# Grouped attention: how the row maxima and the outputs are turned, and when the next stage's weights are loaded

### What is the reference?

```python
k = (x @ Wk.T).reshape(b, s, N_KV, HEAD_DIM).transpose(0, 2, 1, 3)
...
qg = q.reshape(b, N_KV, N_GROUPS, s, HEAD_DIM)
scores = jnp.einsum('bkgqd,bkld->bkgql', qg, k) * SCALE
attn = jax.nn.softmax(scores, axis=-1)
out = jnp.einsum('bkgql,bkld->bkgqd', attn, v)
```

### What does the change do?

The negated maxima sit in a 128 by 32 tile (16 columns used, the others zero), which VectorE transposes in blocks of 32 by 32; the parts are 32 columns wide, and each goes out in four transfers instead of one. TensorE turns the output back into the bank O itself, and the value products of the next head wait for VectorE's reading of it. Value products keep to later steps at a head's start. SyncE issues the weight loads behind the first head's maxima, and GpSimd waits for them ahead of its first fold instead of at its start.

```diff
--- before.py
+++ after.py
@@ -1756,22 +1756,23 @@
             NE = NH * PER
             LEAD = 22
             NR = 18
+            BL = 32
             pr = s.sb("pr", [P, NR, 512])
-            nm = [s.sb(f"nm{i}", [P, 4 * NQ]) for i in range(2)]
-            mT = s.sb("mT", [4 * NQ, P])
-            mrem = s.sb("mrem", [4 * NQ, 2, P])
-            mpart = s.sb("mpart", [4 * NQ, 3, P], BF16)
+            nm = [s.sb(f"nm{i}", [P, BL]) for i in range(2)]
+            mT = s.sb("mT", [P, BL])
+            mrem = s.sb("mrem", [P, 2, BL])
+            mpart = s.sb("mpart", [P, 3, BL], BF16)
             Ot = s.sb("Ot", [P, 512])
             rinv = s.sb("rinv", [P, 4, NQ])
             Mb = [s.ps(f"M{i}", [P, SEQ]) for i in range(2)]
             Eb = s.ps("E", [P, 3, 512])
             Ob = s.ps("O", [P, 512])
-            turned_out, w_in, folded = s.sem("turned_out"), s.sem("w_in"), s.sem("folded")
+            turned_out, w_in, folded, cleared = (s.sem(x) for x in ("turned_out", "w_in", "folded", "cleared"))
             q_in = [s.sem(f"q_in{i}") for i in range(SLOTS)]
             e_in = [s.sem(f"e_in{i}") for i in range(SLOTS)]
             m_done, m_read, split_done, max_in = s.sem("m_done"), s.sem("m_read"), s.sem("split_done"), s.sem("max_in")
             s_done, e_done, pv_done, o_out = s.sem("s_done"), s.sem("e_done"), s.sem("pv_done"), s.sem("o_out")
-            ri_done = s.sem("ri_done")
+            ri_done, out_turned, out_read = (s.sem(x) for x in ("ri_done", "out_turned", "out_read"))
             block = s.block()
 
             at_step = {}
@@ -1779,16 +1780,15 @@
                 first = PER * (h - 1) - LEAD
                 for r in range(4 * NQ):
                     at_step.setdefault(first + 2 * r, []).append(("row", h, r))
-                at_step.setdefault(first + PER + 2, []).insert(0, ("max", h, 0))
-                at_step.setdefault(PER * (h + 1) + 10, []).insert(0, ("out", h, 0))
+                at_step.setdefault(first + PER + 1, []).append(("max", h, 0))
+                at_step.setdefault(PER * (h + 1) + 9, []).insert(0, ("out", h, 0))
             value_step = {}
             for h in range(NH):
                 for half in range(2 * QT):
-                    at = (10, 11, 12, 13)[half] if half < 4 else 2 * half + 7
+                    at = half + 13 if half < 6 else 2 * half + 7
                     value_step.setdefault(PER * h + at, []).append((h, half // 2, half % 2))
             START, END = min(at_step), max(max(at_step), max(value_step)) + 1
             items = [x for t in range(START, END) for x in at_step.get(t, [])]
-            no = {x: i for i, x in enumerate(items)}
 
             groups = [(e, min(e + (2, 0, 1)[e % 3], NE)) for e in range(NE) if e % 3 != 1]
             group_of = {e: g for g, (a, b) in enumerate(groups) for e in range(a, b)}
@@ -1804,7 +1804,7 @@
                 def split(h):
                     pool.wait_ge(turned_out, h + 1)
                     if h >= 1:
-                        pool.wait_ge(max_in, 16 * 3 * h)
+                        pool.wait_ge(max_in, 16 * 3 * (P // BL) * h)
                     nc.gpsimd.tensor_copy(mpart[:, 0, :], mT[:, :]).then_inc(split_done, 1)
                     pool.wait_ge(split_done, 5 * h + 1)
                     nc.gpsimd.tensor_tensor(mrem[:, 0, :], mT[:, :], mpart[:, 0, :],
@@ -1818,11 +1818,14 @@
                     nc.gpsimd.tensor_copy(mpart[:, 2, :], mrem[:, 1, :]).then_inc(split_done, 1)
 
 
-                pool.wait_ge(w_in, 16 * len(loads))
+                for i in range(2):
+                    nc.gpsimd.memset(nm[i][:, :], 0.0).then_inc(cleared, 1)
                 for h in range(NH):
                     split(h)
                     if 2 <= h < 2 + len(folds):
                         i = h - 2
+                        if i == 0:
+                            pool.wait_ge(w_in, 16 * len(loads))
                         if i:
                             pool.wait_ge(folded, 2 * i)
                         for out, a, b, op in folds[i]:
@@ -1845,16 +1848,18 @@
 
                 for n in range(SLOTS):
                     load(n)
-
-                for dst, src in loads:
-                    sp.dma_start(dst, src).then_inc(w_in, 16)
                 for h in range(NH):
                     n, _, _, qh = place(h)
                     for x in range(3):
                         sp.wait_ge(split_done, 5 * h + 2 * x + 1)
                         row = EROW + FULL + x
-                        sp.dma_start(Q[n % SLOTS][row:row + 1, qh, :, :].rearrange("o s (t n) -> o (s t) n", n=P),
-                                     mpart[:, x, :]).then_inc(max_in, 16)
+                        queries = Q[n % SLOTS][row:row + 1, qh, :, :].rearrange("o s (t i r) -> o i (s t) r",
+                                                                               i=P // BL, r=BL)
+                        for i in range(P // BL):
+                            sp.dma_start(queries[:, i], mpart[BL * i:BL * i + 4 * NQ, x, :]).then_inc(max_in, 16)
+                    if h == 0:
+                        for dst, src in loads:
+                            sp.dma_start(dst, src).then_inc(w_in, 16)
                     if qh == 0 and 1 <= n < NUNIT - 2:
 
                         sp.wait_ge(s_done, group_of[h * PER - 1] + 1)
@@ -1864,7 +1869,7 @@
             def _(pe):
                 def row_half(h, r, x):
                     n, b, kv, qh = place(h)
-                    i = no["row", h, r]
+                    i = h * 4 * NQ + r
                     if x == 0 and i >= 2:
                         pe.wait_ge(m_read, i - 1)
                     if x == 0 and qh == 0 and r == 0:
@@ -1876,21 +1881,12 @@
                     if x == 1:
                         mm.then_inc(m_done, 1)
 
-                def turned(x):
-                    kind, h, r = x
-                    i = no[x]
-                    out = Mb[i % 2]
-                    if i >= 2:
-                        pe.wait_ge(m_read, i - 1)
-                    if kind == "max":
-                        pe.wait_ge(m_read, no["row", h, 4 * NQ - 1] + 1)
-                        mm = nc.tensor.transpose(out[0:4 * NQ, 0:P], nm[h % 2][:, :], consts["ident"][:, :])
-                    else:
-                        pe.wait_ge(o_out, h + 1)
-                        for c in range(4):
-                            mm = nc.tensor.transpose(out[:, c * P:(c + 1) * P], Ot[:, c * P:(c + 1) * P],
-                                                     consts["ident"][:, :])
-                    mm.then_inc(m_done, 1)
+                def turn_out(h):
+                    pe.wait_ge(o_out, h + 1)
+                    for c in range(4):
+                        mm = nc.tensor.transpose(Ob[:, c * P:(c + 1) * P], Ot[:, c * P:(c + 1) * P],
+                                                 consts["ident"][:, :])
+                    mm.then_inc(out_turned, 1)
 
                 def key_score(e):
                     g = group_of[e]
@@ -1902,7 +1898,7 @@
                     if k == 0:
                         if qh == 0:
                             pe.wait_ge(e_in[n % SLOTS], 16 * 6 * (n // SLOTS + 1))
-                        pe.wait_ge(max_in, 16 * 3 * (h + 1))
+                        pe.wait_ge(max_in, 16 * 3 * (P // BL) * (h + 1))
                     rows = slice(EROW, EROW + FULL + 3)
                     mm = nc.tensor.matmul(Eb[:, e % 3, :], K[n % SLOTS][rows, kt * P:(kt + 1) * P],
                                           Q[n % SLOTS][rows, qh, j % 2 * 2 + j // 2, :], start=True, stop=True)
@@ -1913,8 +1909,8 @@
                     if 0 <= t < NE:
                         key_score(t)
                     for x in at_step.get(t, []):
-                        if x[0] != "row":
-                            turned(x)
+                        if x[0] == "out":
+                            turn_out(x[1])
                     m = t + PER + LEAD
                     if 0 <= m < NH * PER:
                         row_half(m // PER, m % PER // 2, m % 2)
@@ -1924,7 +1920,7 @@
                     k = h * QT + kt
                     cols = slice(256 * half, 256 * half + 256)
                     if kt == 0 and half == 0 and h >= 1:
-                        pe.wait_ge(o_out, h)
+                        pe.wait_ge(out_read, h)
                     if half == 0:
                         pe.wait_ge(e_done, group_of[k * NQ + NQ - 1] + 1)
                     for j in range(NQ):
@@ -1947,7 +1943,7 @@
                 def copy_o(h):
                     act.wait_ge(pv_done, 2 * QT * (h + 1))
                     if h >= 1:
-                        act.wait_ge(m_done, no["out", h - 1, 0] + 1)
+                        act.wait_ge(out_turned, h)
                     nc.scalar.activation(Ot[:, :], Ob[:, :], ACT.Copy).then_inc(o_out, 1)
 
                 copied = 0
@@ -1966,32 +1962,32 @@
 
             @block.vector
             def _(dve):
+                dve.wait_ge(cleared, 2)
```

(19 more changed lines are left out.)

### What does the profiler show before the change?

How to read it: one execution, slowest core, us unless ns; L and a number is a source line. 1 busy time by engine, 2 the same in 40 slices (tenths; PEclk the granted TensorE clock), 3 DMA queues, 4 the chain that set the end, 5 groups by cost and what they waited for, 6 DMA issues and landing times. The chain is left out here.

```text
span 1682.9 us, 29302 instructions; the slowest of 8 cores (1673.9 to 1682.9 us)
## 1 busy us (share of the span) xinstructions
PE 1455.5 (86%) x11544; PEld 1029.3 (61%) x11544; DVE 1045.2 (62%) x2002; ACT 850.9 (51%) x1607; POOL 366.2 (22%) x400
## 2 busy tenths in 40 slices
PE   5999999999986878568654999989898798999997
PEld 4999999999974645457300222222223387899986
DVE  4777777777655535545663887888860544666552
ACT  3777777777665310024202766676766231444452
POOL 3233332323224312114200130000000201232220
PEclk9999999999997885579855998898989899899997
DMA  2100101000000100000231000000000002222210
GB/s 100 38 8 32 39 9 37 33 32 2 1 1 1 39 8 3 9 0 7 84 122 59 13 15 23 25 25 25 2 2 7 0 1 76 76 76 78 96 29 7
DMA packets 19385, 52.12 MB, mean 31 GB/s; under 512 B 4393, under 2 KB 6953, under 8 KB 16690
## 3 DMA queue, kind: packets, MB, share of 16 engines
q1 hardware_dynamic: 19250, 50.25, 9.1%
HBM read 47.81 MB, written 2.23 MB: 30 GB/s over the span
## 5 line engine op out<-in xcount | busy, mean ns | idle before, releaser
L1976 DVE TENSOR_REDUCE ga5m_nm<-ga5m_M 128x1 f32<-128x1024 f32 x256 | 303.0, 1221 | 94.4 <-PE ga5m_M L1873 94.3
L1959 ACT ACTIVATE ga5m_pr<-ga5m_E 128x1024 f32<-128x1024 f32 x341 | 261.8, 812 | 178.1 <-PE ga5m_E L1907 177.7
L1873 PE MATMUL ga5m_M<-ga_K,ga_Q 48*128 48x512 bf16 x512 | 193.0, 435 | 33.7 <-DMA ga_Q<-ga_qs 21.0
L1907 PE MATMUL ga5m_E<-ga_Q,ga_K 51*128 51x512 bf16 x512 | 179.3, 407 | 47.7 <-ACT ga5m_pr L1959 24.7
L1931 PE MATMUL ga5m_O<-ga5m_pr,ga_Vx 128*32 128x256 f32 x2048 | 173.3, 420 | 0.1
L1907 PEld LDWEIGHTS ga5m_E<-ga_Q,ga_K 51*128 51x128 bf16 x512 | 36.1, 95 | 186.5 <-issue 97.3
L278 POOL TENSOR_TENSOR all_X<-all_X,at_part 128x512 f32<-128x512 f32 x64 | 82.5, 1289 | 266.5 <-ACT at_part L462 266.5
L589 DVE CUSTOM_DVE_ANT_0 at_S<-at_S,at_cap 128x128 f32<-128x128 f32 (+7 forms) x128 | 97.2, 760 | 19.3 <-PE at_S L322 19.3
L1931 PEld LDWEIGHTS ga5m_O<-ga5m_pr,ga_Vx 128*32 128x32 f32 x2048 | 44.2, 113 | 86.2 <-issue 58.2
L470 ACT ACTIVATE at_prob<-at_S,at_nmin 128x128 f32<-128x128 f32 (+7 forms) x128 | 94.6, 739 | 1.7 <-DVE at_nmin L589 1.7
L1209 DVE TENSOR_TENSOR ff_hf<-ff_sil,ff_up 128x512 f32<-128x512 f32 (+1 forms) x56 | 36.2, 646 | 87.3 <-ACT ff_sil L1109 87.3
(11 more groups left out here) (459 smaller groups left out, 4219.1 us busy)
## 6 DMA issues: line engine op xcount, KB each, us to landing
at_raw<-in_pack SPq DMA_DIRECT2D x8, 1027.0 KB, 6.7
at_slope<-in_slopes SPq DMA_DIRECT2D x16, 512.0 KB, 4.0
at_raw_qk<-in_qk SPq DMA_DIRECT2D x16, 256.0 KB, 4.4
at_raw_vo<-in_vo SPq DMA_DIRECT2D x16, 256.0 KB, 4.3
ga_Q<-ga_qs SPq DMA_DIRECT2D x16, 192.0 KB
at_traw<-in_gu SPq DMA_DIRECT2D x8, 256.0 KB, 3.1
ga_Q<-ga_qs SPq DMA_DIRECT2D x16, 128.0 KB
s_wug<-in_ug SPq DMA_DIRECT2D x1, 2048.0 KB, 12.2
```

The source lines that it names most:

```text
L1873: mm = nc.tensor.matmul(Mb[i % 2][:, x * 512:(x + 1) * 512], Q[n % SLOTS][0:FULL, qh, slot, q0:q0 + P], K[n % SLOTS][0:FULL, x * 512:(x + ...
L1907: mm = nc.tensor.matmul(Eb[:, e % 3, :], K[n % SLOTS][rows, kt * P:(kt + 1) * P], Q[n % SLOTS][rows, qh, j % 2 * 2 + j // 2, :], start=Tru ...
L1959: nc.scalar.activation(pr[:, a % NR:a % NR + b - a, :].rearrange("p a n -> p (a n)"), Eb[:, a % 3:a % 3 + b - a, :].rearrange("p a n -> p ...
L1976: nc.vector.tensor_reduce(nm[h % 2][:, r:r + 1], src[:, :], AX.X, ALU.max, negate=True).then_inc(m_read, 1)
```

### What were the times without the change?

| | us |
|---|---|
| median of 3 runs | 1706.6 (1703.85 to 1776.76) |
| the profiled execution, its own time | 1684.65 |
| its span | 1682.9 |
| TensorE busy, share of the span | 1455.5, 86% |
| VectorE busy | 1045.2, 62% |
| ScalarE busy | 850.9, 51% |
| GpSimd busy | 366.2, 22% |
| key-score matmuls of the stage (L1907) | 179.3 busy, 512 |
| maxima matmuls (L1873) | 193.0 busy, 512 |
| value matmuls (L1931) | 173.3 busy, 2048 |
| row maxima on VectorE (L1976) | 303.0 busy, 256 |
| exponentials on ScalarE (L1959) | 261.8 busy, 341 |

### Faster or slower?

The kernel now needs 1.4% less time.

The changed kernel takes 1678.7 us (median of 5 runs) against 1706.6 us before. The ratio is 0.9857, with a 95% interval of 0.9808 to 0.9905, so 24 us less, between 16 and 33. The ratio leaves out executions in which one half of the chip ran at a lower granted clock (1767.41 and 1792.23 us of the changed kernel, 1776.76 of the one before). The profiled execution took 1677.14 us, the slowest core's span in it was 1675.4 us.

A forecast was written before the change was run, and what follows sets the result against it. The prediction took TensorE as the nearest thing to a bound, its own work capping the gain. From 1706.6 us it took 20 us net at the start and 17 us over the heads, giving 1670 us, range 1650 to 1694.

The forecast's parts named there:

- TensorE bounds the stage, and its idle time of 2.4 us a head is what can be gained.: In mid-stage TensorE, busy 90.05 of 100 us, is nearest to a bound; each 23.7 us head leaves it 2.4 us idle.
- The turns give 1.1 us a head, 17 us in all.: At each head, about half of TensorE's 2.4 us idle time goes: 1.1 us over 15 heads, -17 us.
- The start gives 22.8 us, since twelve transfers issue in 8.8 us and land in 1.6.: At the stage's start, almost all of TensorE's 22.8 us wait for the first maxima goes, despite twelve transfers.
- The second head's maxima wait 3 us behind the weights.: At the start, the second head's maxima queue behind the weight loads: 3 us off the gain, net -20 us.
- Small transfers may cost 2 us of issue each, and then it ends slower.: Rival over 16 heads: twelve transfers at 2 us issue each take 27.6 us against 23.7 a head; 1749 us; slower 0.06.

### Why the total fell inside the forecast range, and its parts were off

The forecast was 1670 us, 37 us less, in a range of 1650 to 1694; measured were 1678.7 us and 24 us less (16 to 33). It had put 0.52 on a gain of over 2% and 0.42 on less; it was 1.4%. In the stage itself the eight cores' mean fell by 26.9 us, from 437.0 to 410.1. The main cause: 16.2 us come from the start (first maxima matmul to first key score), where GpSimd no longer waits for the next stage's weights. The other 10.7 us come from the heads and the tail behind them, and are the difference of two larger numbers. The maxima turned by VectorE, with the output turned as before, take 28.1 us out of the heads; the output part of the change (its turn in bank O, with the value products at later steps) puts 12.2 us back there and 5.4 us into the tail.

- *TensorE bounds the stage, and its idle time of 2.4 us a head is what can be gained.* The engine is the bound, 90.59 us busy of 100 after the change. But its busy time was taken for fixed work that caps the gain, and that step failed. It holds stretches in which the engine runs at half its clock and is still shown busy. Over the heads TensorE was idle for 30.6 us before and for 31.2 us after, so of the idle time nothing was gained. What fell is the time at the lower clock: the mean granted clock there rose from 0.909 to 0.937, which is worth about 10.5 of the 15.9 us (an estimate: length times what the clock lacks to 1.00). With the output turned as before and the maxima by VectorE the clock was 0.963 and the heads took 313.7 us, of which 4.0 us came from idle time and about 19 from the clock.
- *The turns give 1.1 us a head, 17 us in all.* The heads gave 15.9 us, but the tail took 5.2 back. That 15.9 lies so near to 17 is luck: the idle time that was to be halved stayed, and a gain of 28.1 us met a loss of 12.2. The forecast named the new wait of the value products for VectorE and gave it no price, and did not see that the later steps of the value products thin out TensorE's work; that step failed too. With the output turned in its own bank and the products at their early steps, TensorE's weight loads waited 28.6 us in 15 waits on one core, and the heads took 335.4 us instead of 313.7. With only the late steps the heads took 318.3 us and the tail 48.7 instead of 39.5.
- *The start gives 22.8 us, since twelve transfers issue in 8.8 us and land in 1.6.* The issue was nearly right (7.54 us). The step that failed is the landing, taken from the quiet middle of the stage. The last of the twelve took 10.7 us, and TensorE still stood for 6.8 to 8.5 us. Holding the weights back until the maxima had landed cut the start from 39.3 to 36.7 us; with the third of the three slots' loads (queries and keys for the first heads) moved behind as well it was 30.7 us and the first stall was gone. So 2.6 us were the weights issued right behind and 6.0 us the slots' loads issued ahead. The Trainium skill, *DMA: Bandwidth & Descriptors*, section "Queues, rings and completion order", says that descriptors on one DMA engine are consumed in ring order and that a transfer's semaphore update lands only after that engine's earlier writes; the trace agrees: with the weights held back, the slots' loads flowed at 50 GB/s until just before 890 us, and the last maxima transfer, issued by 884.0, landed right behind them.
- *The second head's maxima wait 3 us behind the weights.* They did not: seven cores waited at the first head only, and one waited 8.5 us there and 0.3 us at one more place. When the weights and a slot's loads were both issued behind the first maxima, the wait at the second head was 5.3 to 8.7 us, so the mechanism exists, but not at this size here. With this 3 us taken off, the forecast for the start was 20 us; it gave 16.2.
- *Small transfers may cost 2 us of issue each, and then it ends slower.* They cost 0.63 us each. They are not free where they are waited for: with both turns changed and the weight order as before, the start was 60.4 us against 55.5 before.

The parts do not add up. The weight order alone takes 12.1 us out of the stage and the turns alone 6.4, together 18.5, where both give 26.9. Alone, the turns pay 4.9 us for twelve transfers where everything waits for them. Alone, the weight order has a start of 42.3 us instead of 39.3; there the weights are issued 5.4 us sooner behind the maxima, which would explain it, but no run tests that. These two make 7.9 of the 8.4 us.

The granted clock runs through all of it. In 96 middle intervals between heads its mean is 0.932 before, 0.956 changed, and 0.979 with the output part undone, and the intervals take 23.9, 22.7 and 22.0 us. It falls again and again: 73 of the 96 intervals before the change are below 0.99. The Trainium skill, *TensorE: Matmul & The Clock Gate*, section "HAM oscillation — how this bites in real kernels", says that in a loop with a DMA wait in each pass the half clock came back in every pass. The traces agree that it comes back with the loop, and show it with far shorter waits: at one head's turn 0.50 was granted right after 3 us in which TensorE was busy for 1.92 and no single wait was over 0.53 us.

What is left open: what exactly makes the granted clock fall, and how much of its share the waits themselves bring about. The split into idle time and clock is an estimate from the traces, and each kernel of the heads' experiments was executed once.

### What carries over to other kernels?

Price a transfer's landing where it will be issued, with what is queued ahead of it on the same engines, and not from the median of a quiet stretch. A buffer freed from one conflict can be bound to another: before turning a result back into the bank that it was accumulated in, ask who must read it before the next accumulation, and what that engine has queued ahead. When TensorE is the bound, a busy share of 90% still hides half-clock time, so count matmuls in a window beside the busy time and the clock.

### What was not expected of the hardware?

- The tail's length follows the granted clock. With both turns as before and only the weight order changed, seven cores took 39.7 to 39.8 us at a clock of 1.00 and one core 50.6 us at 0.73. With the turns changed it was 41.9 us at 0.92, 43.2 at 0.88 and 54.4 at 0.65, in cores that ran the same instructions: the slowest tail is 12.5 us longer than the fastest.
- A 1 KB transfer landed in 1.7 us in the middle of the stage and in 10.7 us behind the slots' loads and ahead of the weights, though the mean share of the DMA engines was only 0.15 in the 7 us (890 to 897) in which the twelve were issued behind those loads.
- Splitting 128 by 32 instead of 16 by 128 made GpSimd's cast 0.21 us instead of 0.28 and its subtraction 0.24 instead of 0.42, with twice the elements, on 128 partitions instead of 16.
- VectorE's transpose of 128 by 32 took 0.20 us, less than the copy of TensorE's result that it replaces (0.27 us).
